# Two gate products per iteration placed ahead of row 7's scores, in the four iterations without an output projection

**Trace summary.** One profiled execution on the slowest core, in us unless ns is written; L12 is line 12 of the kernel. 1 busy time (PEld: TensorE's weight loads), 2 busy tenths in 40 slices (PEclk: granted clock), 3 DMA queues, 4 the chain that ended last, 5 costly groups with the idle time before them and its releaser, 6 DMA issues.

```text
span 1302.0 us, 32424 instructions
## 1 busy us (share of the span) xinstructions
PE 1236.5 (95%) x11748; PEld 825.3 (63%) x11749; DVE 1037.5 (80%) x2615; ACT 896.6 (69%) x1527; POOL 875.5 (67%) x1017
## 2 busy tenths in 40 slices
PE   4999999988999998999999999999999999999988
PEld 3444444436776766676767667777767676776664
DVE  8888878777788788787888787888878787878762
ACT  4322323237887878787878788888878787878770
POOL 1332232117777777788888887878878788887882
PEclk9999999988999999999999999999999999999999
DMA  8598999844546465666767665657676656666555
GB/s 270 163 251 241 256 265 234 212 144 94 127 100 145 98 140 93 136 120 139 140 124 159 123 158 111 152 113 159 124 149 123 142 128 135 147 125 149 106 110 122
DMA packets 427599, 196.07 MB, mean 151 GB/s; under 512 B 339248, under 2 KB 396592, under 8 KB 427440
## 3 DMA queue, kind: packets, MB, share of 16 engines
q1 hardware_dynamic: 409024, 177.22, 61.5%
q10 hardware_dynamic: 18416, 16.78, 4.9%
HBM read 72.89 MB, written 42.21 MB: 88 GB/s over the span
## 4 chain that ended last, share of the span: by engine, by line
PE 34%; POOL 17%; ACT 9%; issue 7%; DMA 6%; SPq 3%; DVE 2%; ACTq 0%; DVEq 0%; POOLq 0%
PE bank L1515 12%; PE bank L1529 9%; POOL row L1212 8%; PE bank L1491 5%; DMA shared<-xn_parts 4%; POOL fuse L1194 3%; ACT probs L1259 3%; POOL probs L1060 3%; PE pair L1453 3%; PE pair L209 2%; SPq L1096 2%; ACT row L1283 2%; ACT fuse L1298 2%; DMA q_st<-m_row 2%; PE pair L1467 2%
## 5 line engine op out<-in xcount | busy, mean ns | idle before, releaser
L1269 ACT ACTIVATE p<-pair,s_exp 128x512 f32<-128x512 f32 (+1 forms) x384 | 243.5, 634 | 159.5 <-PE pair L1453 158.0
L1212 POOL TENSOR_TENSOR row<-row 128x896 f16<-128x896 f32 (+1 forms) x128 | 256.4, 2012 | 14.2 <-ACT row L1283 14.1
L1259 ACT CAST probs<-p 128x512 f16<-128x512 f32 (+1 forms) x384 | 214.6, 559 | 13.0 <-POOL p L1206 10.3
L1060 POOL TENSOR_TENSOR probs<-p,probs 128x512 f16<-128x512 f32 x192 | 221.8, 1159 | 0.2
L1515 PE MATMUL bank<-shared,wg 128*128 128x256 f16 x1536 | 203.3, 276 | 7.0 <-DMA shared<-xn_parts 6.8
L1515 PE MATMUL bank<-shared,wu 128*128 128x256 f16 x1536 | 204.4, 277 | 0.0
L1529 PE MATMUL bank<-wd,fuse 128*128 128x512 f16 x768 | 191.7, 380 | 0.8 <-DVE ff_out L1376 0.8
L1395 DVE TENSOR_REDUCE row_top<-pair 128x1 f32<-128x896 f32 (+1 forms) x128 | 147.5, 1153 | 40.3 <-PE pair L1471 39.9
L1206 POOL TENSOR_SCALAR_AFFINE_SELECT p<-p 128x128 f32<-128x128 f32 (+1 forms) x256 | 110.6, 436 | 101.5 <-ACT p L1269 100.3
L1515 PEld LDWEIGHTS bank<-shared,wg 128*128 128x128 f16 x1536 | 142.8, 99 | 34.2 <-DMA shared<-xn_parts 12.4
L1194 POOL TENSOR_TENSOR fuse<-fu,fuse 128x512 f16<-128x512 f32 x96 | 118.1, 1230 | 63.3 <-ACT fuse L1298 63.2
(11 more groups left out here) (152 smaller groups left out, 2107.8 us busy)
## 6 DMA issues: line engine op xcount, KB each, us to landing
q_st<-q_parts SPq DMA_DIRECT2D x192, 64.0 KB, 2.6
k_st<-k_parts SPq DMA_DIRECT2D x192, 64.0 KB, 2.0
v_parts<-res SPq DMA_DIRECT2D x8, 1056.0 KB, 7.0
v_sb<-v_parts SPq DMA_DIRECT2D x64, 132.0 KB, 2.2
xn_parts<-x_t SPq DMA_DIRECT2D x16, 512.0 KB, 8.9
q_parts<-qk_st SPq DMA_DIRECT2D x32, 256.0 KB, 5.6
k_parts<-qk_st SPq DMA_DIRECT2D x32, 256.0 KB, 3.9
shared<-xn_parts SPq DMA_DIRECT2D x16, 512.0 KB, 4.8
```

What stands on the lines that cost most here:

```text
L1060: ops.tensor_tensor(probs[n % 2][:, LO, at], p32[e % RING][:, 0:UNIT_WIDTH[u]], probs[n % 2][:, HI, at], ALU.subtract).then_inc(signal, 1)
L1212: nc.gpsimd.tensor_tensor(row16[r][:, w:2 * w], row32[r][:, :], row16[r][:, 0:w], ALU.subtract).then_inc(row_lo, 1)
L1259: nc.scalar.copy(probs[n % 2][:, HI, u * 512:u * 512 + w], p32[e % RING][:, 0:w]).then_inc(p_hi, 1)
L1269: nc.scalar.activation(p32[e % RING][:, 0:w], st_bank[u % 2][:, 0:w], ACT.Exp, scale=s_exp[:, :]).then_inc(exp_done, 1)
```

**Timings so far.**

| | before |
|---|---|
| time, median of 3 runs | 1303.51 us (1301.19 to 1303.71) |
| profiled execution | 1303.7 us, span 1302.0 us |
| TensorE matmul busy | 1236.5 us (95%) |
| VectorE / ScalarE / GpSimd busy | 1037.5 (80%) / 896.6 (69%) / 875.5 us (67%) |
| gate products, 1536 matmuls | 203.3 us |
| chain that ended last, share of TensorE | 34% |

**Computes.**

```python
x = L0_attn_x                                   # (4, 1024, 512)
xn = layernorm(x)
# attention, 16 heads of 32, causal
q, k, v = (heads(xn @ W.T) for W in (Wq, Wk, Wv))
probs = softmax(where(causal, q @ k.T / sqrt(32), min))
attn = (probs @ v) @ Wo.T
# feed-forward, 512 -> 1536 -> 512, weights rounded to fp8
gate = silu((xn @ gate_w) * gate_scale)
up = (xn @ up_w) * up_scale
ffn = ((gate * up) @ down_w) * down_scale
return x + attn + ffn
```

**Modification.** Tables of steps now exist in three kinds: for iteration 0, for iterations 1 to 3, and for those from 4 on. In the first two kinds gate product 6 stands at step 20 and not 22, and gate product 10 at step 29 and not 31. These are steps 2 of the third and fourth head, one step ahead of row 7's scores. The up products stay. In iteration 0 the first fuse conversion (ScalarE and GpSimd) stands at step 10 and not 15.

```diff
-GATE_STEP = {4: 0, 6: 1, 8: 2, 14: 3, 16: 4, 18: 5, 22: 6, 23: 7, 25: 8, 27: 9, 31: 10, 33: 11}
-UP_STEP = {5: 0, 7: 1, 13: 2, 15: 3, 17: 4, 18: 5, 22: 6, 24: 7, 26: 8, 27: 9, 31: 10, 34: 11}
-TANH_STEP = {k + 1: f for k, f in UP_STEP.items()}
-SWIGLU_STEP = {k + 2: f for k, f in UP_STEP.items()}
-
-FUSE_STEP = {**{k + 3: f // 2 for k, f in UP_STEP.items() if f > 1 and f % 2 == 1}, 15: 0}
+GATE_STEP = ({4: 0, 6: 1, 8: 2, 14: 3, 16: 4, 18: 5, 20: 6, 23: 7, 25: 8, 27: 9, 29: 10, 33: 11},
+             {4: 0, 6: 1, 8: 2, 14: 3, 16: 4, 18: 5, 20: 6, 23: 7, 25: 8, 27: 9, 29: 10, 33: 11},
+             {4: 0, 6: 1, 8: 2, 14: 3, 16: 4, 18: 5, 22: 6, 23: 7, 25: 8, 27: 9, 31: 10, 33: 11})
+UP_STEP = ({5: 0, 7: 1, 13: 2, 15: 3, 17: 4, 18: 5, 22: 6, 24: 7, 26: 8, 27: 9, 31: 10, 34: 11},
...
+def behind_up(steps):
+
+    return tuple({k + steps: f for k, f in table.items()} for table in UP_STEP)
+
+
+TANH_STEP = behind_up(1)
+SWIGLU_STEP = behind_up(2)
+
+FUSE_STEP = tuple({k: f // 2 for k, f in table.items() if f % 2 == 1} for table in behind_up(3))
+FUSE_STEP = (FUSE_STEP[0],) + tuple({15 if p == 0 else k: p for k, p in table.items()} for table in FUSE_STEP[1:])
...
+def kind(it):
+
+    return min(it, 1) if it < LAG else 2
+
+
+def at_step(tables, it, k):
+
+
+    found = [(tables[kind(it)][k], it)] if k in tables[kind(it)] else []
+    if it > 0 and k + STEPS in tables[kind(it - 1)]:
+        found.append((tables[kind(it - 1)][k + STEPS], it - 1))
     return found
...
-                        if k in GATE_STEP:
-                            feed_forward(0, GATE_STEP[k], it)
-                        if k in UP_STEP:
-                            feed_forward(1, UP_STEP[k], it)
+                        for f, t in at_step(GATE_STEP, it, k):
+                            feed_forward(0, f, t)
+                        for f, t in at_step(UP_STEP, it, k):
+                            feed_forward(1, f, t)
```

More of the change, by code:

```diff
@@ L141 @@
 ADD_DOWN_STEP = {5: 0, 14: 1}
-GATE_STEP = {4: 0, 6: 1, 8: 2, 14: 3, 16: 4, 18: 5, 22: 6, 23: 7, 25: 8, 27: 9, 31: 10, 33: 11}
-UP_STEP = {5: 0, 7: 1, 13: 2, 15: 3, 17: 4, 18: 5, 22: 6, 24: 7, 26: 8, 27: 9, 31: 10, 34: 11}
-TANH_STEP = {k + 1: f for k, f in UP_STEP.items()}
-SWIGLU_STEP = {k + 2: f for k, f in UP_STEP.items()}
-FUSE_STEP = {**{k + 3: f // 2 for k, f in UP_STEP.items() if f > 1 and f % 2 == 1}, 15: 0}
+GATE_STEP = ({4: 0, 6: 1, 8: 2, 14: 3, 16: 4, 18: 5, 20: 6, 23: 7, 25: 8, 27: 9, 29: 10, 33: 11},
+             {4: 0, 6: 1, 8: 2, 14: 3, 16: 4, 18: 5, 20: 6, 23: 7, 25: 8, 27: 9, 29: 10, 33: 11},
+             {4: 0, 6: 1, 8: 2, 14: 3, 16: 4, 18: 5, 22: 6, 23: 7, 25: 8, 27: 9, 31: 10, 33: 11})
+UP_STEP = ({5: 0, 7: 1, 13: 2, 15: 3, 17: 4, 18: 5, 22: 6, 24: 7, 26: 8, 27: 9, 31: 10, 34: 11},
+           {5: 0, 7: 1, 13: 2, 15: 3, 17: 4, 18: 5, 22: 6, 24: 7, 26: 8, 27: 9, 31: 10, 34: 11},
+           {5: 0, 7: 1, 13: 2, 15: 3, 17: 4, 18: 5, 22: 6, 24: 7, 26: 8, 27: 9, 31: 10, 34: 11})
+def behind_up(steps):
[4 more added lines that the diff above has]
+FUSE_STEP = (FUSE_STEP[0],) + tuple({15 if p == 0 else k: p for k, p in table.items()} for table in FUSE_STEP[1:])
 SPLIT_STEP = {12: 0, 20: 1}
```

**Outcome.** Change in run time: -0.38%.

| | before | after |
|---|---|---|
| time, median | 1302.89 us (1301.19 to 1310.58, 12 runs) | 1298.59 us (1295.75 to 1301.19, 12 runs) |
| ratio after/before | | 0.9962 (95%: 0.9947 to 0.9977) |
| span of the profiled execution | 1302.0 us | 1296.9 us |
| TensorE matmul busy | 1236.5 us | 1230.7 us |
| granted clock over the span | 0.988 | 0.995 |

A forecast was written before the change was run, and what follows sets the result against it. VectorE's reduction bounds the late stretches at full clock, a late TensorE at the low clock. Five of eight stretches at about 1 us give 5 us, with at most 0.5 us lost in iteration 0: 1298.5 us, range 1294.5 to 1303.0.

The forecast's parts named there:

- The moved product fits into the gap and delays nothing: Third and fourth heads, iterations 0 to 3: eight gate products of 0.87 to 1.04 us fit the 1.40 us gap.
- At the full clock nothing is gained, since the third maxima product waits for VectorE's reduction: Behind gate and up products: VectorE's reduction ends at 384.07 regardless; TensorE's wait grows from 0.19 to about 1 us.
- The gain lies in the late stretches at the low clock, five of eight, 1.57 us late in the one that was read: Behind the gap at low clock: gate to third maxima product takes 3.39 us, not 1.82; TensorE is late by 1.57.
- The gate leaves the late stretch, so an up product at the low clock still ends before VectorE: Behind the gap: with the gate moved, an up product of about 1.7 us at low clock still ends before VectorE.
- the 5 us: Total gain taken for the third and fourth heads of iterations 0 to 3: five late stretches at about 1 us each.
- About 1 us for each of five stretches, as part falls where TensorE waits anyway: Iterations 0 to 3: some 9 us of clock loss, part falling in TensorE waits, so 5 us gained.
- Up to 0.5 us lost by the fuse conversion in iteration 0: Iteration 0: one fuse conversion moves ahead on ScalarE, costing 0.5 us at most.
- The rival: the low clock falls on the moved products, 1307.5 us: Moved gates take 1.89 us in the 1.40 us gap; row 7 0.5 us late eight times, 4 us; slower: 0.06.

**Why the prediction was right in its numbers, and where its mechanism failed.**

The main cause of the measured outcome is TensorE's clock. Before, in the third and fourth heads of iterations 0 to 3, TensorE stood idle 1.31 to 1.57 us ahead of the scores of the last row (row 7) and 0.64 us more before the maxima's scores, and in five of these eight heads its clock then fell from 2.4 to 1.2 GHz (a gate product took up to 1.91 us in place of 1.04). With a gate product in the first gap the granted clock from 400 to 532 us rose from 0.97 and 0.95 to 1.00, and the time fell from 1302.89 to 1298.59 us, ratio 0.9962 (0.9947 to 0.9977). What shows the cause is the kernel that only fills the gap, by computing these products a second time, and takes nothing away: 1295.14 us against 1303.53, ratio 0.9945 (0.9919 to 0.9972). The kernel that only leaves the products out, with the gap open, took 1304.24 us, ratio 1.0003 (0.9978 to 1.0028). Over one profiled execution each of five kernels, eight such heads in each, none of 20 heads with the gap filled fell to the low clock, and 11 of 20 with it open did.

The Trainium skill, in "TensorE: Matmul & The Clock Gate", section "A second HAM failure mode: psum-queue depth-cycling", tells of a kernel in which TensorE idles briefly between groups of matmuls often enough that its clock goes back and forth between its two levels. The trace before agrees: gaps of 1.31 to 1.57 us, one in each of the eight heads, and gate products of 1.04 us in some heads and of up to 1.91 us in others.

Step by step, with "late stretch" for the time from a head's first product for the maxima, right behind the two gaps, to its third:

- *The moved product fits into the gap and delays nothing.* Right. In the third head of iteration 1 the gap shrank from 1.40 to 0.52 us, and row 7's scores still came right behind the exponential they wait for.
- *At the full clock nothing is gained, since the third maxima product waits for VectorE's reduction.* Right. Where the clock had not fallen before, the late stretch went from 1.99 to 1.98 us and from 1.95 to 1.96, and the wait for VectorE grew from 0.19 to 0.78 us (about 1 us was forecast). 0.87 us for each of eight products would have been 7 us, and was not there.
- *The gain lies in the late stretches at the low clock, five of eight, 1.57 us late in the one that was read.* Right as to place and number: there were five, which became 1.15 to 1.60 us shorter, and all eight together 6.86 us. The clock's loss in iterations 0 and 1 was taken to be like that in 2 and 3; iteration 0 had two of the five low phases and iteration 1 none.
- *The gate leaves the late stretch, so an up product at the low clock still ends before VectorE.* This step failed as the reason for the gain. It took the falls of the clock as given and bought slack against them. The trace after has none of them left in these heads. With that slack alone, the gate products left out and the gap open, the late stretches were short (1.95 to 1.99 us), but the low phase ran on into products behind, where no wait hides it. From the fourth head's third maxima product to the next iteration's took up to 1.34 us more than before (16.09 and not 14.75), and in two heads the granted clock over 12 us was 0.72, where it was 0.86 around each low phase before. The median did not fall. So the 5 us came out by luck in this step: a late stretch is as short with its low phase prevented as with it hidden, but the median fell only where it was prevented. The clock's fall had to be seen as something that the gap brings on and the change removes.
- *About 1 us for each of five stretches, as part falls where TensorE waits anyway.* Right in size, for another reason in part. The late stretches gave 6.86 us, and the whole stage, from iteration 0 to the start of iteration 4, 5.85 (247.35 to 241.50 us). From the third heads' first maxima product to the fourth heads' it gave 4.52. The fourth heads' late stretches gave 2.52, but only 1.54 reached the next iteration, because its first gate product waits for the feed-forward tile's DMA, which is released over GpSimd and the transposed copy of row 7: these four waits grew from 2.07 us in all to 3.26. With only the third heads' product moved the time was 1299.86 us, ratio 0.9981 (0.9963 to 0.9999).
- *Up to 0.5 us lost by the fuse conversion in iteration 0.* Right: the wait ahead of row 7's scores in the second head grew from 1.39 to 1.91 us, with the conversion (0.61 us on ScalarE) just ahead of the exponential that it waits for, and the way from the first head's to the second head's first maxima product from 14.20 to 14.49 us. In the kernel with one product moved and this conversion in its old place it was 14.20.
- *The rival: the low clock falls on the moved products, 1307.5 us.* It did not happen: no moved product took more than 1.04 us in the profiled execution.

**What to carry to other kernels.**

Where TensorE is the limit, read the granted clock by windows and look for the same matmul at two durations: the idle ahead of the slow ones may cost more than its own length. Filling such a gap with work that is there anyway, or even with work that is thrown away, paid here; making the products behind it fewer did not, as the clock fell all the same and the low phase ran on into what comes next. And before summing up what earlier products bring, look for what waits next: here VectorE's reduction took the gain at the full clock, and a DMA behind another engine's chain took part of the rest.

**What the runs showed of the hardware.**

A TensorE gap of 1.31 to 1.57 us, and another of 0.64 us soon after, were enough for its clock to fall in some heads and not in others with the same gaps: in five of eight before; with the third heads' gaps filled, in two of the four fourth heads; with the two gate products left out, in all four fourth heads (gaps of 1.31 us) and in none of the third heads, whose gaps were longer (1.40 to 1.56 us). With a product of 1.04 us in the gap, which left 0.43 to 0.63 us of it, none of 20 heads fell. So the length of the gap alone does not decide among the open ones, and what does was not isolated.

In the kernel before, the time goes with the clock from run to run. Of its 23 runs beside the experiments, the five with a granted clock of 0.992 or 0.993 took 1296.35 to 1300.80 us; the eleven with 0.987 to 0.989 took 1301.67 to 1314.16. In the 12 runs after, the clock was 0.993 to 0.996; in the 8 with the gap filled and nothing taken away, 0.993 to 0.996; in the 10 with the products left out, 0.987 to 0.992. Within these last 10 the time does not follow it (1304.56 and 1305.47 us at 0.987, 1300.67 and 1305.45 at 0.992). Low phases thus seem to be part of the spread of times in the kernel before. The rest is not explained: profiled executions reached the changed stage at times up to 4.24 us apart (290.97 to 295.21 us) over the same code.
